# Recurrent state, attention and routed experts on one core: the reset gate from two sums of products, and the first and last groups in another order

### Which function is being tuned?

```python
def cell(h, x):
    gi = x @ W_ih + b_ih
    gh = h @ W_hh + b_hh
    i_r, i_z, i_n = jnp.split(gi, 3, axis=-1)
    h_r, h_z, h_n = jnp.split(gh, 3, axis=-1)
    r = jax.nn.sigmoid(i_r + h_r)
    z = jax.nn.sigmoid(i_z + h_z)
    n = jnp.tanh(i_n + r * h_n)
    h_new = (1.0 - z) * n + z * h
...
x = x + attention(gru(x), Wq, Wk, Wv, Wo, bo)
y = conv(x, cond_2048[:, None, :]) + conv_b
x = x + ffn(y, router_w, w1, w2, w3)      # top 2 of 8 experts, silu(y w1) * (y w2) @ w3
```

### Which lines change?

The recurrence's weights are stored by gate and loaded in four pieces, ahead of the rest of the input. The candidate's products go into one bank; reset and update gates have their own, single columns. With state = 0.5 kept + fresh, the reset gate's state products are taken as kept times half the weights plus fresh times the weights, each after its own transpose; candidate and update gate still use the whole state, now summed from the two transposed parts. The update gate's bias and inputs are issued between the two sums. The projection of a chunk stands after the inputs of a step. In attention the loops are rotated, so that the first two output splits of a group stand at the end of the round before; the last two groups are merged in one function in which half of the output projection comes after the values, the last attention half has its own banks, and the last output projection adds onto the banks of the one before, channels first. In the experts the sums use four banks in place of two, the router comes an expert later, and the last output tiles are stored one by one.

```diff
+            def add_state(bank, cols, rows, w, last=True):
+                for k in range(KC):
+                    for c in range(CB):
+                        mm = pe.matmul(bank[BATCH * c:BATCH * (c + 1), cols], rows[:, k, :], w[:, k, c, :],
+                                       start=False, stop=last and k == KC - 1, skip_group_check=True)
+                return mm
+
+            def gru_inputs(t, u):
+                pe.wait_ge(reset_ready, t + 1)
+                pe.matmul(gate_r, ones16[:, :], bias16[:, CW:2 * CW], start=True, stop=False, skip_group_check=True)
+                pe.matmul(gate_n(u), ones16[:, :], bias_n, start=True, stop=False, skip_group_check=True)
                 pe.wait_ge(x_ready, t + 1)
...
+                add_input(ps_s[:, 0, :], slice(0, CW), R, u)
+                add_input(ps_o[:, u, :], slice(0, CW), N, u)
+            def gru_state(t, u):
+                half = whh_half.rearrange("p (k c g) -> p k c g", k=KC, c=CB)
+                pe.wait_ge(half_ready, 1)
+                pe.wait_ge(kept_turned, t + 1)
+                add_state(ps_s[:, 0, :], slice(0, CW), by_batch(keptT), half, last=False)
+                pe.wait_ge(wih_loaded[1], 16)
+                pe.wait_ge(fresh_ready, t + 1)
+                pe.matmul(gate_z, ones16[:, :], bias16[:, 3 * CW:4 * CW], start=True, stop=False, skip_group_check=True)
+                add_input(ps_s[:, 1, :], slice(0, CW), Z, u).then_inc(x_projected, 1)
+                pe.wait_ge(fresh_turned, t + 1)
+                add_state(ps_s[:, 0, :], slice(0, CW), by_batch(freshT), whh[:, R]).then_inc(reset_gates, 1)
+                pe.wait_ge(whh_loaded[1], 16)
                 pe.wait_ge(state_ready, t + 1)
...
+                add_state(ps_o[:, u, :], slice(CW, 2 * CW), stateT[:, 1 - u], whh[:, N]).then_inc(cand_gates, 1)
+                add_state(ps_s[:, 1, :], slice(0, CW), stateT[:, 1 - u], whh[:, Z]).then_inc(update_gates, 1)
...
+                    gru_inputs(i * 2 + (STEPS // 2 + u), u)
                     project_chunk(i, u)
+                    gru_state(i * 2 + (STEPS // 2 + u), u)
...
+                    nc.vector.scalar_tensor_tensor(kept, update, 1.0, state[:, :], ALU.add, ALU.mult).then_inc(kept_ready, 1)
+                    dve.wait_ge(kept_ready, t + 1)
+                    nc.vector.transpose(keptT, kept).then_inc(kept_turned, 1)
                     dve.wait_ge(cand_ready, t + 1)
...
+                    dve.wait_ge(fresh_ready, t + 2)
+                    nc.vector.transpose(freshT, fresh[:, :]).then_inc(fresh_turned, 1)
+                    nc.vector.scalar_tensor_tensor(state[:, :], kept, 0.5, fresh[:, :], ALU.mult, ALU.add).then_inc(state_new, 1)
+
+                    dve.wait_ge(hs_saved, t + 1)
+                    dve.wait_ge(kept_turned, t + 2)
+                    dve.wait_ge(fresh_turned, t + 2)
+                    nc.vector.scalar_tensor_tensor(stateT[:, u, :, :].rearrange("p e b -> p (e b)"), keptT, 0.5, freshT,
+                                                   ALU.mult, ALU.add).then_inc(state_ready, 1)
...
-            sp.dma_start(state[:, :], h0).then_inc(h0_loaded, 16)
-            sp.dma_start(xT[:, :, 0:X_FIRST, :], x_t[:, :, 0:X_FIRST, :]).then_inc(x_first_loaded, 16)
-            sp.dma_start(wih, w_ih).then_inc(wih_loaded, 16)
-            sp.dma_start(whh, w_hh).then_inc(whh_loaded, 16)
+            sp.dma_start(wih[:, R:N + 1], w_ih[:, R:N + 1]).then_inc(wih_loaded[0], 16)
+            sp.dma_start(whh[:, R], w_hh[:, R]).then_inc(whh_loaded[0], 16)
+            sp.dma_start(whh[:, N:Z + 1], w_hh[:, N:Z + 1]).then_inc(whh_loaded[1], 16)
+            sp.dma_start(wih[:, Z], w_ih[:, Z]).then_inc(wih_loaded[1], 16)
+
+            sp.wait_ge(wih_loaded[1], 16)
             sp.dma_start(xT[:, :, X_FIRST:STEPS, :], x_t[:, :, X_FIRST:STEPS, :]).then_inc(x_loaded, 16)
...
+            def last_groups(g):
+
+                attend(g, 0)
+                score(g + 1, 0)
+                attend(g, 1)
+                pe.wait_ge(qk_products, g * 4 + 8)
+                pe.wait_ge(x2_updated, g * 4 + 4)
+                project_o(g, HALF_FIRST[0:2])
+                score(g + 1, 1)
+                pe.wait_ge(v_w_ready, g + 1)
+                project_v(g + 1)
+                project_o(g, HALF_FIRST[2:4])
+                attend(g + 1, 0)
+                attend(g + 1, 1)
+                project_o(g + 1, CHANNELS_FIRST)
...
-                mm = three(ps_o[:, e % 2, q * DIM:(q + 1) * DIM],
+                mm = three(sums(e)[:, q * DIM:(q + 1) * DIM],
...
-                    if first and e == 0:
+                    if first and e == 1:
                         route_tokens()
...
-                        if not (first and e < 4):
-                            pe.wait_ge(combined, n * EXPERTS + (e - 3))
+                        if not (first and e < 6):
+                            pe.wait_ge(combined, n * EXPERTS + (e - 5))
```

More of the change, by code:

```diff
@@ L87 @@
 CHUNK = STEPS // A_HALF
-X_FIRST = 2 * A_SPLIT + 2
-WARM = 24
+X_FIRST = 4
+R, N, Z = range(3)
+WARM = 18
 KEEP = 11
@@ L158, in block_kernel, with by_batch @@
         prods = arena[:, 2 * qk_cols:4 * qk_cols].rearrange("p (u n c) -> p u n c", u=2, n=2)
-        conv_raw = w_gru[:, :, :, :, :].rearrange("p a k c g -> p (a k c g)")[:, 0:CH_GROUPS * STEPS]\
+        gru_room = turned[:, :, :, :].rearrange("p a r t -> p (a r t)")
+        keptT, freshT = (gru_room[:, n * CW:(n + 1) * CW] for n in range(2))
+        whh_half = gru_room[:, 2 * CW:(2 + KC * CB) * CW]
+        def by_batch(a):
+            return a.rearrange("p (k b) -> p k b", k=KC)
+        conv_raw = w_gru[:, :, :, :, :, :].rearrange("p a n k c g -> p (a n k c g)")[:, 0:CH_GROUPS * STEPS]\
             .rearrange("p (g t) -> p g t", g=CH_GROUPS)
@@ L198, in v_w, with gate_n, sums, attended_in @@
             return w[:, V_AT + k * VW:V_AT + (k + 1) * VW]
+        gate_r, gate_z, update = ps_s[:, 0, 0:CW], ps_s[:, 1, 0:CW], ps_s[:, 1, CW:2 * CW]
+        bias_n = bias16[:, :].rearrange("p (a n c) -> p a n c", a=2, n=2)[:, :, 0, :]
+        def gate_n(u):
+            return ps_o[:, u, 0:2 * CW].rearrange("p (a c) -> p a c", a=2)
         def scores(half):
             return ps_s[:, half, :].rearrange("p (r t) -> p r t", t=STEPS)
+        def sums(e):
+            return ps_o[:, e % 4, :] if e % 4 < 2 else ps_qk[:, e % 4, :]
+        def attended_in(g, half):
+            return ps_s if isinstance(g, int) and (g, half) == (GROUPS - 1, 1) else ps_o
         def over(table, n):
@@ L210, in block_kernel @@
         x_first_loaded = sem("x_first_loaded")
-        wih_loaded = sem("wih_loaded")
-        whh_loaded = sem("whh_loaded")
+        wih_loaded = [sem(f"wih_loaded{part}") for part in range(2)]
+        whh_loaded = [sem(f"whh_loaded{part}") for part in range(2)]
+        half_ready = sem("half_ready")
         bias_loaded = sem("bias_loaded")
@@ L342, in _ @@
                     .then_inc(stored, 16)
-            sp.wait_ge(stored, 16 * QUARTERS)
+            for q in range(QTILES):
+                sp.wait_ge(tile_done, q + 1)
+                sp.dma_start(out[QUARTERS - 1, q], out_f[:, (QUARTERS - 1) * QTILES + q, :]).then_inc(stored, 16)
+            sp.wait_ge(stored, 16 * (QUARTERS - 1 + QTILES))
         @block.tensor
@@ new lines, in add_input @@
+            def add_input(bank, cols, gate, u):
+                for k in range(KC):
+                    for c in range(CB):
+                        mm = pe.matmul(bank[BATCH * c:BATCH * (c + 1), cols], x_now[:, u, k, :], wih[:, gate, k, c, :],
+                                       start=False, stop=False, skip_group_check=True)
+                return mm
+            def add_state(bank, cols, rows, w, last=True):
+                for k in range(KC):
+                    for c in range(CB):
+                        mm = pe.matmul(bank[BATCH * c:BATCH * (c + 1), cols], rows[:, k, :], w[:, k, c, :],
+                                       start=False, stop=last and k == KC - 1, skip_group_check=True)
+                return mm
@@ L396, in _ @@
             keep_clock(WARM, ps_qk[:, 0, :])
[L397 to L401, removed]
+            pe.wait_ge(ones_ready, CB)
+            pe.wait_ge(bias_ready, 1)
+            pe.wait_ge(wih_loaded[0], 16)
+            with pe.Fori(0, A_HALF) as i:
                 for u in range(2):
-                    gru_step(i * 2 + u, u)
+                    gru_inputs(i * 2 + u, u)
+                    gru_state(i * 2 + u, u)
             pe.wait_ge(w_split, -(-QK_COLS // SPLIT_STEP))
-            with pe.Fori(0, A_HALF - 1) as i:
+            with pe.Fori(0, A_HALF - 2) as i:
                 for u in range(2):
-                    gru_step(i * 2 + (STEPS // 2 + u), u)
+                    gru_inputs(i * 2 + (STEPS // 2 + u), u)
                     project_chunk(i, u)
-            for u in range(2):
-                gru_step(STEPS - 2 + u, u)
+                    gru_state(i * 2 + (STEPS // 2 + u), u)
```

(166 more changed lines are left out.)

234 lines of the change are left out of this document (108 added, 126 removed).

### What does the profiler show before the change?

One profiled execution on the slowest core, in us unless ns is written; L12 is line 12 of the kernel. 1 busy time (PEld: TensorE's weight loads), 2 busy tenths in 40 slices (PEclk: granted clock), 3 DMA queues, 4 the chain that ended last, 5 costly groups with the idle time before them and its releaser, 6 DMA issues.

```text
span 408.0 us, 14047 instructions
## 1 busy us (share of the span) xinstructions
PE 376.0 (92%) x5664; PEld 271.0 (66%) x5664; DVE 296.5 (73%) x653; ACT 240.8 (59%) x440; POOL 228.9 (56%) x180
## 2 busy tenths in 40 slices
PE   8777788889997999999999999999999898999995
PEld 3555567766656566566666665665666587888884
DVE  2444444556898869869868868788697987888876
ACT  1346666646697568386486586585685844343342
POOL 9435666665877348949849769769789400000000
PEclk9999999999998999999999999999999999999999
DMA  7940000002010100200300201100000000000000
GB/s 262 432 180 0 0 2 1 0 2 104 2 54 2 52 1 0 78 25 0 103 0 11 92 0 51 51 0 26 26 2 2 2 3 2 0 27 22 5 26 26
DMA packets 5974, 17.06 MB, mean 42 GB/s; under 512 B 960, under 2 KB 2368, under 8 KB 5568
## 3 DMA queue, kind: packets, MB, share of 16 engines
q1 hardware_dynamic: 5808, 16.49, 11.5%
q10 hardware_dynamic: 144, 0.26, 0.2%
HBM read 15.70 MB, written 1.05 MB: 41 GB/s over the span
## 4 chain that ended last, share of the span: by engine, by line
PE 71%; DVE 16%; ACT 5%; issue 3%; DMA 2%; POOL 0%; SPq 0%; DVEq 0%; POOLq 0%; ACTq 0%
PE ps_qk L350 10%; PE ps_qk L351 9%; PE ps_qk L352 9%; PE ps_o L475 7%; PE ps_s L457 6%; PE ps_o L373 5%; PE ps_o L350 5%; PE ps_o L352 5%; PE ps_o L351 5%; PE ps_s L350 3%; PE ps_s L352 3%; PE ps_s L351 3%; DVE stateT L860 2%; DMA w_gru<-w_hh_dram 2%; DVE state L856 2%
## 5 line engine op out<-in xcount | busy, mean ns | idle before, releaser
L1156 POOL TENSOR_TENSOR arena<-arena 128x1024 f32<-128x1024 f32 x32 | 75.6, 2365 | 47.4 <-DVE arena L879 47.4
L675 ACT COPY k_bd<-arena 32x1024 f32<-32x1024 f32 x64 | 66.8, 1044 | 3.0 <-POOL arena L1156 2.1
L875 DVE TENSOR_TENSOR arena<-ps_qk,tab 128x1024 f32<-128x1024 f32 x32 | 38.8, 1214 | 26.9 <-PE ps_qk L352 26.9
L699 ACT COPY p_bd<-turned 32x512 f32<-32x512 f32 x62 | 38.2, 616 | 28.5 <-DVE turned L908 27.7
L350 PE MATMUL ps_qk<-hs_hi,w_lo 128*128 128x512 f16 (+2 forms) x184 | 53.2, 315 | 0.9 <-POOL hs_lo L1134 0.9
L351 PE MATMUL ps_qk<-hs_lo,w_hi 128*128 128x512 f16 (+2 forms) x184 | 53.0, 314 | 0.0
L352 PE MATMUL ps_qk<-hs_hi,w_hi 128*128 128x512 f16 (+2 forms) x184 | 53.0, 314 | 0.0
L373 PE MATMUL ps_o<-w_gru,stateT 128*32 128x128 f32 x512 | 20.6, 278 | 17.9 <-DVE stateT L860 17.3
L475 PE MATMUL ps_o<-p_bd,v_s 128*64 128x128 f32 x512 | 33.0, 284 | 4.4 <-DVE o_lo L923 3.6
L350 PE MATMUL ps_s<-o_hi,w_lo 128*128 (+1 forms) x128 | 34.9, 273 | 1.6 <-DVE o_lo L1008 1.4
L475 PEld LDWEIGHTS ps_o<-p_bd,v_s 128*64 128x64 f32 x512 | 29.2, 142 | 9.3 <-issue 5.4
(11 more groups left out here) (137 smaller groups left out, 979.1 us busy)
## 6 DMA issues: line engine op xcount, KB each, us to landing
raw_qk<-w_qk_dram SPq DMA_DIRECT2D x6, 512.0 KB, 3.3
arena<-w_first_dram SPq DMA_DIRECT2D x1, 2520.0 KB, 15.2
arena<-w_first_dram SPq DMA_DIRECT2D x1, 2100.0 KB, 19.9
raw_v<-w_v_dram SPq DMA_DIRECT2D x7, 256.0 KB, 2.6
raw_o<-w_o_dram SPq DMA_DIRECT2D x7, 256.0 KB, 2.7
w_gru<-w_conv_dram SPq DMA_DIRECT2D x1, 1024.0 KB, 4.8
out_dram<-arena SPq DMA_DIRECT2D x4, 256.0 KB, 2.1
w_gru<-w_ih_dram SPq DMA_DIRECT2D x1, 768.0 KB, 6.0
```

Source lines behind the costliest of these rows:

```text
L675: last = nc.scalar.copy(k_bd[rows, :, half * BH:(half + 1) * BH, h, :], k_s[rows, :, half * BH:(half + 1) * BH, :])
L699: last = nc.scalar.copy(p_bd[part, half, :, STEPS * b:STEPS * (b + 1)], turned[part, half, :, :])
L875: nc.vector.tensor_tensor(into[:, 0].rearrange("p a b t -> p (a b) t"), src.rearrange("p a b t -> p (a b) t"), over(cos, 2 * BH), ALU.mult)
L1156: nc.gpsimd.tensor_tensor(into, both[:, 0], both[:, 1], ALU.add).then_inc(qk_rotated, 1)
```

### What were the times without the change?

| | |
|---|---|
| time, median of 3 | 408.59 us (408.44 to 409.84) |
| the profiled execution's own time | 409.74 us |
| its span in the trace | 408.0 us |
| TensorE matmul (PE) busy | 376.0 us, 92% |
| VectorE (DVE) busy | 296.5 us, 73% |
| ScalarE (ACT) busy | 240.8 us, 59% |
| GpSimd (POOL) busy | 228.9 us, 56% |
| one VectorE instruction of the recurrence (L841, 128x64, mean) | 222 ns |
| chain that ended last | PE 71%, DVE 16%, ACT 5%, issue 3%, DMA 2% |

### What was expected?

The prediction took the recurrence as about 84 us of serial steps and TensorE as nearly always busy between the two touched stages. Recurrence, start and last groups with experts summed: 408.6 - 3.5 - 1 - 5.5 = 398.6 us, range 392 to 406.

### Faster or slower?

The edit cost 2.1% of the run time.

The changed kernel took 417.88 us (median of 5 runs, 415.84 to 419.56), the kernel before 409.62 us beside it; ratio 1.0206, interval [1.0171, 1.0241]: slower, by 1.7 to 2.4%. The profiled execution is the shortest of the five (415.84 us, span 414.0 us), so the trace shows 6 us of the 8.

What follows compares the result with a forecast made beforehand.

Steps and rivals of the forecast that it cites:

- The reset gate no longer waits for the state's sum: Recurrence step: dropping one VectorE instruction (0.22 us) and a narrower group were to net about -0.25 us where TensorE has slack.
- No gain in the other 16 steps: Recurrence steps with projection: TensorE's load of 2.65 us, from seven narrow groups, biases, shape changes and projection, leaves no gain.
- The recurrence begins about 1 us earlier: Start: last weights, awaited until 9.9 us, are put first and needed in pieces, so the recurrence begins about 1 us earlier.
- The last groups and the experts regain 5.5 us: Last attention groups through first experts: reordered projections and fewer additions regain about 4 us, later routing and deeper sums 1.5.
- the two lacks that were to shrink: Last groups and after: TensorE lacks 1.8 us and 1.35 us in two stretches, waiting for softmax and turned channels.
- The way to a slower time: Recurrence: TensorE limits every step, 2.64 + 0.4 us, or +13 us, giving 415 us; slower by over 0.5% had chance 0.10.

### Why was the prediction wrong?

**The outcome and its main cause.** 398.6 us were forecast and 417.88 measured. The new recurrence is the cause: with the old recurrence put back and the rest of the change kept, the kernel took 405.26 us, 12.6 us less than the whole change and 3.9 less than the kernel before. The forecast had the recurrence and its start 4.5 us shorter; in the trace they are 10.3 us longer: 4.3 between the second and third step, 3.6 in twelve steps with projections between them, the rest mostly in the last steps, where two more stops take 1.35. The largest single part is a stop of TensorE in the second step. With the reset gate taken in one sum, and all else kept, that stop was gone and the kernel took 412.01 us, 5.9 less. In the traces its recurrence ended 5.0 us earlier, and 4.4 of them were there by the third gate. So the two sums themselves cost little; what cost, as far as these traces show, was the place at which their extra products made TensorE stop.

**The reset gate no longer waits for the state's sum: about -0.25 us a step.** This step failed. The gate's fresh products did not wait for the state, but they stood in TensorE's order behind the kept products and the update gate's bias and inputs: the turned fresh part was there at 40.01 us, its products began at 40.51, when the whole turned state was already there (40.37). The prediction priced the delay at 0.2 us and took a path through fresh; the path that sets the step went through the update gate, its tanh, the kept part and its products, 2.64 us around. With the bias and inputs put ahead of the kept products the step was 2.43 us, which shows the order as the limit; with the two sums given up it was 2.655 in place of 2.64, which shows what they had won: 0.015 us.

**No gain in the other 16 steps, 2.65 us.** TensorE's load there was judged rightly as the limit, but mis-sized: twelve of these steps took 2.94 us on average. Every other one took about 2.76 us with no idle time of TensorE in it (63.88 to 66.64 us), which is its load; the others took about 3.0. With the projections taken out the twelve took 2.75 on average, and every other one was back at 2.64. The prediction added groups and changes of shape without the waits in between. In the changed kernel's timeline a narrow group ahead of a float16 product takes 0.36 us (kept products from 39.77, bias at 40.13), and not the 0.23 that the sum used.

**What no term held: a stop at a fixed place of the program.** In the second step TensorE stood still for 3.11 us in the middle of a group, and then ran at a granted clock of 0.57 on average for 4 us; from the second to the third reset gate this cost 4.3 us. With 12 warm-up products more the stop came 11 products earlier in the program and still took 2.83 us; with two large loads held back it took 1.41; with one sum, and so 16 products less in a step, it was gone. So it stands at a count of products (218 and 219). In the last four steps there are two more such stops, 0.44 and 0.91 us after 3723 and 3850 products; with the 12 more they came after 3724 and 3850, and with one sum three came after 3088, 3215 and 3342, each 127 apart. That reads as a wait for code; no run shows what TensorE waited for. The Trainium skill, page "Runtime: NRT & Kernel Launch", section "Instruction fetch mechanics", says that an engine's code is fetched in blocks while it executes the one before, which agrees with the fixed count; it calls the cost of the crossing mostly hidden, and if the stops are such crossings, this trace's 3.11 us contradict that. The kernel before passes such a place too, after 221 products, with a wait of 0.24 us in the middle of a group:

```profile
16.30 0.24 PE L373 MATMUL ps_s<-w_gru,stateT 128*32 128x64 f32 x1 [0.24 <-issue]
```

With the old recurrence put back it is 0.38 us, after 221 products again. In the kernel before the DMA engines are as busy at that time (share 0.99 from 15 to 16 us), so the loads alone do not set the length either; why its wait is so short stays open.

**What no term held: GpSimd.** The turned state was a transpose of one buffer and is now a sum of two. While GpSimd splits weights, such a sum ends only when GpSimd does (42.78 + 0.61 against 41.52 + 1.79), and the old transpose did not care (0.25 us within such a split). The timeline of the changed kernel:

```profile
41.52 1.79 POOL L1268 TENSOR_TENSOR w_lo<-arena,w_hi  x1
...
42.78 0.61 DVE L946 SCALAR_TENSOR_TENSOR stateT<-turned 128x64 f32<-128x64 f32 x1
```

and of the kernel before:

```profile
42.63 1.79 POOL L1146 TENSOR_TENSOR w_lo<-arena,w_hi  x1
...
43.87 0.25 DVE L860 STREAM_TRANSPOSE stateT<-state 128x64 f32<-128x64 f32 x1
```

The Trainium skill, page "SBUF — State Buffer", section "Who interferes with whom", says that a VectorE instruction with two inputs in SBUF and a GpSimd instruction that reads SBUF wait for each other; the rows agree. In the changed kernel the sum took 0.61 or 0.62 us in four steps; where nothing else changed, the step was 0.18 us longer, so this is a small part of the 10.3 us. With one sum, where the rest is shorter, it costs 0.37 in every other step from the eleventh on. That GpSimd is the cause is read from the rows; no run took the splitting away.

**The recurrence begins about 1 us earlier.** 0.4 us by the first gate: the weights came earlier, but the first tokens, now third in another queue, landed only at 8.04 us.

**The last groups and the experts regain 5.5 us.** Near in sum, by other parts: 4.2 us in the trace, 3.9 by the run with the old recurrence. From the loop's first full round to the first expert, where the change to the last groups lies and about 4 us were expected, 1.6 were gained, and the second of the two lacks that were to shrink did not (2.20 us against 1.35). 1.4 us came ahead of that round, where no term stood: in the trace of the kernel before TensorE stood idle there from 126 to 128 us, waiting for an attention half to be split, and ran at a granted clock of 0.50 from 128 to 130; the changed kernel has neither at that place. The experts gave 1.2 of the 1.5 expected. That the sum is close is in part luck.

**The way to a slower time.** It was named, as TensorE at the limit of every step and 415 us, and given too little chance. That its time is near the measured one is luck: the first half kept its 2.64 us, and the stops, of which it knew nothing, made up for it.

### What carries over to other kernels?

Starting a product early by splitting its input pays only if the engine's order lets it start: list, for the in-order engine, what stands ahead of it and when that is released, and go once around every loop of the recurrence, not only the one that is shortened. A stage that alternates with others on TensorE has its slack read from rows with its changes of shape and waits, and a group added to every step is paid where that slack was already used. Where a sum replaces a one-input instruction on VectorE, look at what GpSimd does at that time; and where the number of an engine's instructions changes, look in the trace for a stop without a releaser.

### What did the runs show of the hardware?

- TensorE's stop at 218 or 219 products from the start, wherever they fall in the step: 2.83 to 3.89 us in four kernels, and with large loads held back 1.41; at 221 products in the kernel before it was 0.24 us. Later stops without a releaser, of 0.43 to 0.93 us, stood 126 or 127 products apart, the two of the changed kernel with the DMA engines idle. After 3.11 us of standing still the granted clock was 0.57 for about 4 us and groups of 0.43 us took 0.66.
- A VectorE sum of two SBUF buffers took 0.60 to 0.62 us in place of 0.22 when it began while GpSimd was splitting weights, up to 0.82 us, and ended each time 0.1 us or less after GpSimd had; a one-input transpose at the same place took 0.25.
